# A graph network with four message-passing blocks on one core: rows of aligned groups of four edges, loaded and selected in place of 123 gathers

### Which function is being tuned?

```python
def _transformer_conv(x, src, dst, qw, qb, kw, kb, vw, vb, sw, sb):
    q = (x @ qw + qb).reshape(N, HEADS, CH)
    k = (x @ kw + kb).reshape(N, HEADS, CH)
    v = (x @ vw + vb).reshape(N, HEADS, CH)
    alpha = jnp.sum(q[dst] * k[src], axis=-1) * SCALE
    m = jax.ops.segment_max(alpha, dst, num_segments=N)
    a = jnp.exp(alpha - m[dst])
    denom = jax.ops.segment_sum(a, dst, num_segments=N)
    a = a / denom[dst]
    msg = v[src] * a[:, :, None]
    out = jax.ops.segment_sum(msg, dst, num_segments=N).reshape(N, HEADS * CH)
    return out + x @ sw + sb
...
edge_index = jnp.stack([src, dst])
h = jnp.maximum(_layernorm(x, axis=-1), 0.0)
x = x + _L0_gnn_ref(h, edge_index, ...)   # two transformer convolutions
h = jnp.maximum(_layernorm(x, axis=-1), 0.0)
x = x + _L1_gnn_ref(h, edge_index, ...)   # two GAT layers, each node with an edge to itself
h = jnp.maximum(_layernorm(x, axis=-1), 0.0)
x = x + _L2_gnn_ref(h, edge_index, ...)   # attention summed by source
h = jnp.maximum(_layernorm(x, axis=-1), 0.0)
return x + _L3_gnn_ref(h, ..., src, dst, edge_type_474)   # relation attention
```

### What does the change do?

A row is now a pair of a node and an aligned group of four edges (edges 4n to 4n+3), so that the rows of a tile lie in a window of at most 128 such groups. The groups (`quads`, 8 values each) are stored to DRAM once. For each batch SyncE loads four windows of 128 groups and the group number of each row, ScalarE makes a one-hot matrix of these numbers, TensorE multiplies the two, and ScalarE copies the result into `T4S`. Seven batches are done ahead of node phase 0, the others within layer 0, one for each batch. The number of tiles stays 123. A slot now belongs to a row if it lies between the node's first and last edge within the group, which the head works out with further VectorE operations. The buffers of the masks have moved; the diff is cut to its core.

```diff
+AHEAD_OF = 7
...
-    edge4 = dram("edge4", (E, 2 * W), i32)
+    quads = dram("quads", (E // W + P, 2 * W))
+    quad_of = dram("quad_of", (NTP * P,))
...
-            sp.dma_start(edge4.rearrange("(p c) f -> p (c f)", p=EP),
-                         T4B.rearrange("p c s f -> p (c s f)")).then_inc(s_t4, 16)
+            sp.dma_start(quads[0:E // W, :].rearrange("(p c) f -> p (c f)", p=EP),
+                         T4B.rearrange("p c f -> p (c f)")).then_inc(s_t4, 16)
 
             sp.wait_ge(s_ri, 16 * NTL)
             sp.dma_start(RI.rearrange("p r f -> p (r f)"),
                          rowinfo.rearrange("(p r) f -> p (r f)", p=P)).then_inc(s_rild, 16)
             sp.wait_ge(s_fld, 1)
+            sp.dma_start(quad_of.rearrange("(t r) -> t r", t=NTP), QL).then_inc(s_qofw, 16)
             sp.dma_start(starts.rearrange("(t r) -> t r", t=NTP), RF[:, 0, :]).then_inc(s_rstw, 16)
+
+            def quads_of_rows(b):
+                k, _ = quads_in[b]
+                if b >= 2:
+                    sp.wait_ge(s_t4ps, b - 1)
+                sp.dma_start(QOF[:, k, :], at_dram(quad_of, b * SLOTS, [(0, P), (1, SLOTS)])).then_inc(s_qw4[k], 16)
+                for t in tiles_of(b):
+                    sp.load([regs[0]], QBASE[0:1, t:t + 1])
+                    n = sp.snap(regs[0], min_val=0, max_val=E // W)
+                    sp.dma_start(QWIN[:, k, t - b * BT, :], quads[bass.ds(n, P), :]).then_inc(s_qw4[k], 16)
+
+            sp.wait_ge(s_qofw, 16)
+            sp.wait_ge(s_t4, 16)
+            sp.wait_ge(s_fill, N_FILL)
+            sp.wait_ge(s_base, 2)
+            for b in range(AHEAD_OF):
+                quads_of_rows(b)
...
+                    if l == 0 and b + AHEAD_OF < NB:
+                        quads_of_rows(b + AHEAD_OF)
...
-            pool.wait_ge(s_t4, 16)
-            pool.wait_ge(s_eidx, 1)
-            for k, g in enumerate(T4G):
-                for t in g:
-                    nc.gpsimd.indirect_dma_start(
-                        out=T4S[:, t, :], out_offset=None, in_=edge4[:, :],
-                        in_offset=bass.IndirectOffsetOnAxis(ap=EIDX[:, t:t + 1], axis=0)).then_inc(s_t4s[k], 16)
...
-                    for n, g in enumerate(T4G):
-                        if tiles_of(b)[-1] in g:
-                            pool.wait_ge(s_idx, n + 1)
+                    pool.wait_ge(s_idx, b + 1)
...
-            for s in range(W):
-                for f in range(2):
-                    last = nc.scalar.activation(T4B[:, :, s, f], K3[:, 1 + f, s:s + EC], ACT.Copy)
+            for f in range(2):
+                last = nc.scalar.activation(T4B[:, :, f], K3[:, 1 + f, 0:EC], ACT.Copy)
             last.then_inc(s_t4b, 1)
+
+            def quad_onehots(b):
+                k, v = quads_in[b]
+                act.wait_ge(s_qw4[k], v)
+                nc.scalar.activation(QOF[:, k, :], QOF[:, k, :], ACT.Abs, bias=minus_row[:, 0:1]).then_inc(s_oqa, 1)
+                act.wait_ge(s_oqa, b + 1)
+                nc.scalar.activation(QOF[:, k, :], QOF[:, k, :], ACT.Relu, bias=1.0, scale=-1.0).then_inc(s_oq, 1)
+
+            def quads_out(b):
+                n = len(tiles_of(b))
+                act.wait_ge(s_t4ps, b + 1)
+                nc.scalar.activation(T4S[:, b * BT:b * BT + n, :],
+                                     ps_oht[:, 0:2 * W * n].rearrange("p (t f) -> p t f", f=2 * W),
+                                     ACT.Copy).then_inc(s_t4e, 1)
...
+                    if l == 0 and 2 <= b and b + AHEAD_OF - 2 < NB:
+                        quads_out(b + AHEAD_OF - 2)
...
+                        quad_onehots(b + AHEAD_OF)
...
+            act.wait_ge(s_mrow, 1)
+            for b in range(AHEAD_OF):
+                quad_onehots(b)
+                if b:
+                    quads_out(b - 1)
+            quads_out(AHEAD_OF - 1)
             node_phase(0, 0)
...
+                    if l == 0 and 1 <= b and b + AHEAD_OF - 1 < NB:
+                        quads_selected(b + AHEAD_OF - 1)
...
+            def quads_selected(b):
+                k, v = quads_in[b]
+                pe.wait_ge(s_qw4[k], v)
+                pe.wait_ge(s_oq, b + 1)
+                if b and b < AHEAD_OF:
+                    pe.wait_ge(s_t4e, b)
+                if b >= AHEAD_OF:
+                    pe.wait_ge(S["oht"], min(b - AHEAD_OF + 5, NB))
+                for i in range(len(tiles_of(b))):
+                    last = nc.tensor.matmul(ps_oht[:, 2 * W * i:2 * W * (i + 1)], QOF[:, k, i * P:(i + 1) * P],
+                                            QWIN[:, k, i, :], start=True, stop=True)
+                last.then_inc(s_t4ps, 1)
+
+            pe.wait_ge(s_last, 1)
+            for b in range(AHEAD_OF):
+                quads_selected(b)
...
-            link(stt(RWF, EE, float(W), ES[:, 0:NTL], ALU.add, ALU.subtract))
-            link(copy(RWI, RWF))
+            link(copy(RWI, ES[:, 0:NTL]))
+            link(copy(RSI[:], EE))
+            link(tt(CHI[:], RWI, RSI[:], ALU.bitwise_or))
+            link(ts(CHI[:], CHI[:], W - 1, None, ALU.bitwise_and))
+            link(copy(CL, CHI[:]))
+            link(ts(CL, CL, 0.0, None, ALU.is_equal))
+            link(ts(RWF, EE, float(W - 1), None, ALU.add))
+            link(copy(RSI[:], RWF))
+            link(ts(RSI[:], RSI[:], SHW, None, ALU.logical_shift_right))
             link(ts(RWI, RWI, SHW, None, ALU.logical_shift_right))
-            link(copy(RWF, RWI))
+            link(tt(RWF, RSI[:], RWI, ALU.subtract))
+            link(tt(RWF, RWF, CL, ALU.add))
             link(tt(RWF, RWF, VALID, ALU.mult))
...
-            link(stt(FLD[:, 3, :], JR, float(W), RF[:, 1, :], ALU.mult, ALU.add))
-            link(tt(FLD[:, 2, :], RF[:, 2, :], FLD[:, 3, :], ALU.subtract))
-            link(ts(FLD[:, 1, :], FLD[:, 3, :], float(E - 1), None, ALU.min))
+            link(copy(QI, RF[:, 1, :]))
+            link(ts(QI, QI, SHW, None, ALU.logical_shift_right))
+            link(tt(QF, QI, JR, ALU.add))
+            link(stt(FLD[:, 1, :], QF, -float(W), RF[:, 1, :], ALU.mult, ALU.add))
+            link(stt(FLD[:, 2, :], QF, -float(W), RF[:, 2, :], ALU.mult, ALU.add))
+            link(copy(QI, RF[:, 2, :]))
+            link(ts(QI, QI, W - 1, None, ALU.bitwise_and))
+            link(copy(C1, QI))
+            link(ts(C1, C1, 0.0, None, ALU.is_equal))
+            link(stt(C2, FLD[:, 1, :], 0.0, C1, ALU.is_gt, ALU.mult))
+            link(ts(C1, FLD[:, 2, :], float(W), None, ALU.is_lt))
+            link(stt(SS, FLD[:, 2, :], -float(2 * W), C1, ALU.add, ALU.mult))
+            link(stt(C1, FLD[:, 1, :], -float(2 * W + 1), C2, ALU.add, ALU.mult))
+            link(tt(SS, SS, C1, ALU.add))
+            link(ts(SS, SS, float(2 * W), None, ALU.add))
+            link(copy(QI, RF[:, 1, :]))
+            link(ts(QI, QI, W - 1, None, ALU.bitwise_and))
+            link(copy(C2, QI))
+            link(ts(C2, C2, 0.0, None, ALU.is_gt))
+            link(stt(C1, FLD[:, 2, :], 0.0, C2, ALU.is_equal, ALU.mult))
+            link(stt(SS, C1, -0.5, SS, ALU.mult, ALU.add))
+            link(ts(QF, QF, float(E // W), None, ALU.min))
+            link(ts(QL, QF, QF[:, 0:1], None, ALU.subtract))
...
-            copy(EIDX[:], psum[6][:, P:P + NT]).then_inc(s_eidx, 1)
             copy(BASE[:], psum[2][0:1, 0:NT]).then_inc(s_base, 1)
+            copy(QBASE[:], psum[2][0:1, P:P + NT]).then_inc(s_base, 1)
...
+            def sources(b):
+                sl = slice(tiles_of(b)[0], tiles_of(b)[-1] + 1)
+                dve.wait_ge(s_t4e, b + 1)
+                src = T4S[:, sl, :].rearrange("p t (s f) -> p t s f", f=2)[:, :, :, 0]
+                link(tt(KEEP[:, sl], KEEP[:, sl], src, ALU.mult))
+                tt(IDX[:, sl], KEEP[:, sl], SELF[:, sl], ALU.add).then_inc(s_idx, 1)
...
                     below_maximum(b)
                     if kind == "kg":
                         weighed(b)
+                    if l == 0 and 2 <= b and b + AHEAD_OF - 2 < NB:
+                        sources(b + AHEAD_OF - 2)
                     keyed_by_source(l, b)
                 carried(NB - 1)
                 if kind != "kg":
...
             node_phase(0)
-            for k, g in enumerate(T4G):
-                sl = slice(g[0], g[-1] + 1)
-                dve.wait_ge(s_t4s[k], 16 * len(g))
-                src = T4S[:, sl, :].rearrange("p t (s f) -> p t s f", f=2)[:, :, :, 0]
-                link(tt(KEEP[:, sl], KEEP[:, sl], src, ALU.mult))
-                tt(IDX[:, sl], KEEP[:, sl], SELF[:, sl], ALU.add).then_inc(s_idx, 1)
+            for b in range(AHEAD_OF):
+                sources(b)
             row_layer(0)
```

More of the change, by code:

```diff
@@ L111, in build @@
         IDX = sb("IDX", [P, NT, W], i32)
-        EIDX = sb("EIDX", [P, NT], i32)
         NLOC = sb("NLOC", [P, NT])
@@ L117, in build @@
         BASE = sb("BASE", [1, NT], i32)
+        QBASE = sb("QBASE", [1, NT], i32)
+        QWIN = sb("QWIN", [P, 2, BT, 2 * W])
+        minus_row = sb("minus_row", [P, 1])
         XN = sb("XN", [P, NTL, D])
```

(56 more changed lines are left out.)

### Where does the old version spend its time?

One profiled execution on the slowest core, in us unless ns is written; L12 is line 12 of the kernel. 1 busy time (PEld: TensorE's weight loads), 2 busy tenths in 40 slices (PEclk: granted clock), 3 DMA queues, 4 the chain that ended last, 5 costly groups with the idle time before them and its releaser, 6 DMA issues.

```text
span 4821.9 us, 53172 instructions
## 1 busy us (share of the span) xinstructions
PE 2926.7 (61%) x14986; PEld 2247.3 (47%) x14986; DVE 2336.4 (48%) x3607; ACT 1340.1 (28%) x4162; POOL 3445.9 (71%) x3633
## 2 busy tenths in 40 slices
PE   0416666646666546666546666456666508888887
PEld 0115444424444434554434544345565506666666
DVE  2527776445555543333312222454444436666665
ACT  0102222112222121211111211035455214555554
POOL 4677777767777777777777777747777577777770
PEclk9856777666667656556656666678888759999999
DMA  3224444654444643333733333633333564444463
GB/s 106 54 66 132 134 131 136 118 169 134 135 134 135 115 110 69 69 69 69 100 93 69 70 70 68 86 120 105 105 105 105 68 131 122 123 125 127 120 116 89
DMA packets 433320, 506.61 MB, mean 105 GB/s; under 512 B 116941, under 2 KB 337195, under 8 KB 432901
## 3 DMA queue, kind: packets, MB, share of 16 engines
q0 software_dynamic: 139968, 328.83, 32.6%
q1 hardware_dynamic: 293058, 174.37, 12.1%
HBM read 398.14 MB, written 104.73 MB: 104 GB/s over the span
## 4 chain that ended last, share of the span: by engine, by line
POOL 53%; issue 19%; DVE 12%; PE 10%; DMA 5%; SPq 1%; ACT 0%; DVEq 0%; POOLq 0%; ACTq 0%
POOL R L773 38%; POOL R L813 9%; PE bank L1158 3%; POOL T4S L748 2%; DMA outd<-OS 2%; POOL R L794 1%; DVE Z L1688 1%; DVE SCR L1686 1%; DVE SCR L1701 1%; DVE Z L1684 1%; PE bank L1163 1%; PE bank L1160 1%; PE bank L1086 1%; DMA R<-table,IDX 1%; DVE WB L1767 1%
## 5 line engine op out<-in xcount | busy, mean ns | idle before, releaser
L773 POOL DMA_INDIRECT R<-table,IDX x2460 | 2329.6, 947 | 773.9 <-issue 749.5
L1167 PE MATMUL bank<-R,OH 128*128 128x136 f32 (+1 forms) x3936 | 945.6, 413 | 165.3 <-DVE R L1772 84.9
L1167 PEld LDWEIGHTS bank<-R,OH 128*128 128x128 f32 x3936 | 812.7, 301 | 317.8 <-DVE R L1772 108.1
L889 ACT ACTIVATE OS<-bank 128x136 f32<-128x136 f32 (+2 forms) x615 | 199.5, 324 | 2162.5 <-PE bank L1176 1194.8
L1130 PE MATMUL bank<-ident,RMB 128*128 128x128 f32 x615 | 155.2, 400 | 955.1 <-DVE RMB L1714 955.1
L813 POOL DMA_INDIRECT R<-table_q,QDST x488 | 464.3, 951 | 193.2 <-issue 147.4
L1130 PEld LDWEIGHTS bank<-ident,RMB 128*128 128x128 f32 x615 | 98.9, 198 | 981.2 <-DVE RMB L1714 980.4
L1679 DVE TENSOR_TENSOR SCR<-bank,R 128x16 f32<-128x16 f32 (+1 forms) x62 | 11.5, 186 | 727.4 <-DMA R<-table,IDX 727.4
L1158 PE MATMUL bank<-R,OH 128*128 128x259 f32 x984 | 325.1, 414 | 0.0
L1746 DVE TENSOR_TENSOR SU<-SCR,bank 128x128 f32<-128x128 f32 (+4 forms) x155 | 35.5, 229 | 581.5 <-PE bank L1136 571.7
L794 POOL DMA_INDIRECT R<-in_L_gnn_rel_emb,T4S x240 | 234.7, 978 | 99.3 <-issue 72.2
(11 more groups left out here) (275 smaller groups left out, 5335.6 us busy)
## 6 DMA issues: line engine op xcount, KB each, us to landing
R<-table,IDX POOLq DMA_INDIRECT x2460
outd<-OS SPq DMA_DIRECT2D x123, 193.5 KB
R<-rel_rows SPq DMA_DIRECT2D x90, 256.0 KB, 4.2
outd<-OS SPq DMA_DIRECT2D x246, 68.0 KB
outd<-OS SPq DMA_DIRECT2D x246, 64.5 KB
QW<-qtable SPq DMA_DIRECT2D x246, 64.0 KB
rel_rows<-R SPq DMA_DIRECT2D x10, 1536.0 KB, 6.9
QW<-table SPq DMA_DIRECT2D x123, 64.0 KB
```

The source lines that it names most:

```text
L773: nc.gpsimd.indirect_dma_start(out=kv[:, t - b * BT, s, 0:width], out_offset=None, in_=table[l][:, :], in_offset=bass.IndirectOffsetOnAxis ...
L889: nc.scalar.activation(OS[:, t % 4, 0:w], ps_o[t % 2][:, 0:w], ACT.Copy).then_inc(S["os"], 1)
L1167: last = nc.tensor.matmul(ps_o[t % 2][:, 0:w], OH[:, g % 5, i, :], weighted(l, b)[:, i * W + s, :, :].rearrange("p h c -> p (h c)"), start ...
```

### How fast was the old version?

| | before |
|---|---|
| median of 3 runs | 4826.95 us (4822.9 to 4827.27) |
| profiled execution, its own time | 4823.72 us |
| its span | 4821.9 us |
| GpSimd (POOL) busy | 3445.9 us, 71% |
| TensorE (PE) busy | 2926.7 us, 61% |
| VectorE (DVE) busy | 2336.4 us, 48% |
| ScalarE (ACT) busy | 1340.1 us, 28% |
| chain that ended last | POOL 53%, issue 19%, DVE 12%, PE 10%, DMA 5% |
| of it, table gathers (line 773) | 38% |
| of it, gathers of `T4S` (line 748) | 2% |

### What was expected?

GpSimd's queue was taken to set the pace: up to 65 us to gain, less a node phase 30 us later, put the first gather near 259 instead of 294, 35 us earlier. Forecast 4792 us, 8 times in 10 between 4776 and 4812.

### What happened to the run time?

The kernel needs nearly the same time, 0.48% less.

| | before | after |
|---|---|---|
| median | 4826.38 us (4 runs, 4822.9 to 4827.27) | 4800.03 us (4 runs, 4793.54 to 4804.73) |
| ratio | | 0.9952, 95% interval 0.9940 to 0.9964 |
| profiled execution, its own time | 4823.72 us | 4800.91 us |
| its span | 4821.9 us | 4798.6 us |
| GpSimd busy | 3445.9 us | 3327.3 us |

The forecast was 4792 us, 35 us faster, in a range of 4776 to 4812.

What follows compares the result with a forecast made beforehand.

Steps and rivals of the forecast that it cites:

- GpSimd's queue sets the pace of layer 0: Layer 0: GpSimd waits only for issue, a gather each 1.25 us, so moving the first table gather moves the end.
- About 8 us for the longer chain in the head: Head, before node phase 0: about 25 more linked VectorE operations of 0.2 to 0.3 us delay it about 8 us.
- Seven batches of selection delay the node phase: Before node phase 0: seven batches at 4.5 us, begun near 145, end near 180; node phase 30 us later, chain included.
- The added work of SyncE, ScalarE and VectorE stays hidden within layer 0: Layer 0, each batch: about 4 us SyncE, 1.5 ScalarE, under 1 VectorE, hidden behind 16 gathers, 20 us.
- The forecast's way to a slower time: Layer 0: linking four engines stretches 31 batches by 2 us each, 62 us lost against 35, 4854 us; slower, chance 0.07.
- The later layers unchanged: Layers after layer 0: expected to be unchanged by the new selection work.

### Why the prediction came out right, and where its sum was off

The main cause of the faster time is the one forecast. GpSimd's queue no longer carries 123 gathers ahead of the first table gather, which came at 251.92 us instead of 294.16, 42.2 us earlier. That the end gained only 26 us has a main cause that the runs show: the change lets all four slots of the padding rows (which only fill up the last tiles) gather table row 0, these gathers land late, and the node phases behind the layers start late. A few us more went with a lower granted clock of TensorE, which no run separates.

- **GpSimd's queue sets the pace of layer 0, so the first gather moves the layer.** Right. The layer took 620.9 us before and 621.3 us after, and within it GpSimd never waited longer than its 0.3 us between two gathers.
- **About 8 us for the longer chain in the head.** Right as a length, but not as a delay. From VectorE's first work on the loaded row records to the statistic that node phase 0 begins with it took 23.7 us before (126.35 to 150.10) and 31.5 us after (122.11 to 153.60). But the chain began 4.2 us earlier, so its end came only 3.5 us later. The forecast had left its start where it was. The lead arose at the first edge keys that VectorE compares, which it had at 41.38 us instead of 47.82. The changed kernel stores a quarter of the bytes in front of these loads (0.4 MB of groups, by the shapes in the two programs, in place of 1.6 MB); that this is the reason was not tested.
- **Seven batches of selection delay the node phase, to 180 us at 4.5 us a batch.** Right in kind. The one-hots followed each other at (170.41 - 144.13) / 6 = 4.4 us, the last batch was done at 174.1 and the node phase began at 175.4, against 150.1 before; the loads had begun at 139, not near 145. The length was right, 35 us for seven batches; the start was off by 6 us, mostly for the reason in the head just given. So the tables landed near 251.7 instead of 259, which put the gain of the first gather at 42 us, not 35. With four batches ahead instead of seven, and nothing else changed, the first gather came at 238.2 us and the kernel took 4783.6 us: every batch ahead of the node phase delayed the first gather by about 4.6 us.
- **The added work of SyncE, ScalarE and VectorE stays hidden within layer 0.** Right, by the same 620.9 and 621.3 us. The forecast's way to a slower time, that the coupling of four engines would stretch each batch of layer 0 by 2 us, did not come about.
- **"The later layers unchanged", so that the end moves as the first gather does.** This step failed. The lead of 41.9 us at the last gather of layer 0 was 32.5 us at layer 1, 25.5 at layer 2 and 23.3 at the end. The forecast looked at what selection costs and not at which rows the padding would then name. With the padding rows of the changed kernel spread over 712 different groups the lag (the time from the end of layer 0's last gather to VectorE's last products, which read it) fell from 12.96 to 1.89 us and the time from 4800.0 to 4759.7 us. With the padding of the old kernel spread as well, that one took 4805.8 us instead of 4824.2, so with no repeated rows on either side the change is worth 46 us; 41 of them are there at the first gather, and some 7 stand in a stretch that ran at a higher clock in one of the two profiles (last section). With the padding of the old kernel set to zeros in all slots, as the change does, it took 4930.7 us, 106 us more. That fits the smaller loss of the changed kernel, which has 5.6 tiles of padding where the old one has 10.1; no run varied the amount alone. Not all of the lost lead is the late landing: of the 9.4 us lost between layers 0 and 1, 5.5 are the later products (lags of 12.96 and 7.47 us), and 3.2 lie in the end of layer 0 behind them, which took 36.2 us at a mean granted TensorE clock of 0.59 (886.14 to 922.36 us) against 33.0 us at 0.71 before (922.51 to 955.50 us).

The forecast of 4792 us thus came close by two misses of opposite sign, which is luck: 7 us too little gained at the first gather, and nothing for the roughly 19 us (42.2 less 23.3 in the profiled executions) lost behind the layers. In the profiled executions that makes 12 us less gained than the 35 forecast; by the medians it is 8 to 9. The second miss alone would have meant some 4811 us.

### What carries over to other kernels?

When a change replaces how indices are made, ask what the unused entries now point at: a run of gathers that all name one row is not free and not average. Spreading the padding over different rows took 40 us off the changed kernel (some 7 of them perhaps by a clock that does not belong to it) and 18 us off the old one, and cost one small copy. A lead gained early is worth tracing stage by stage to the end; the place where it shrinks names the next cost. Work done ahead of a critical phase should be only as much as the next steps need: four batches of selection ahead in place of seven took 16 us off.

### What did the runs show of the hardware that was not expected?

- Gathers that each name one table row 128 times were served at 0.45 us a packet (the same row in all slots, changed kernel), 0.56 us (the same, old kernel) and 0.41 us (another row in one slot of four, old kernel as written), against 0.16 us with spread rows, in the same stretch at the end of layer 0. In the changed kernel GpSimd kept issuing one gather each 1.25 us, so its own records show nothing; the lag stands only in the wait of the reader.
- With the padding spread in the changed kernel, TensorE was granted a higher clock in node phase 1. These are the stretches of its last projections (window and length in us; busy us of PE, PEld, DVE, ACT and POOL with the number of records; granted clock, DMA share, GB/s), first of the changed kernel, then with its padding spread, then of the old kernel with its padding spread:

```profile
918.00:987.00 69.00, 43.89 (x87) 19.43 (x87) 33.69 (x85) 10.45 (x24) 34.75 (x37) 0.67 0.52 164
```

```profile
905.00:967.00 62.00, 38.14 (x87) 16.22 (x87) 33.74 (x84) 10.44 (x24) 45.17 (x47) 0.78 0.59 182
```

```profile
947.00:1016.00 69.00, 43.95 (x87) 19.46 (x87) 33.71 (x85) 10.45 (x24) 43.94 (x46) 0.67 0.57 171
```

  The same 87 matmul records took 43.9 us at a mean granted clock of 0.67 and 38.1 us at 0.78 (means that lie between the clock's two levels, 1.2 and 2.4 GHz), and the stretch was 7 us shorter. Before its first work there TensorE had stood idle for about as long, 8.3 and 8.7 us. So of the 19.7 us by which layer 1's first gather came earlier (987.14 to 967.41), about 11 are the lag itself and about 7 this clock. The old kernel with its padding spread ran the same records in 43.95 us at 0.67, as slowly as the kernels with repeated rows. So spread padding does not always bring the higher clock, and these 7 us of the 40 cannot be put down to it. There is one profile of each kernel; what raised the clock was not tested.
